# GpSimd waits for the layernorms' shift before it rotates k

### Which function is being tuned?

```python
def _layernorm(x, axis=-1, eps=1e-05):
    m = jnp.mean(x, axis=axis, keepdims=True)
    v = jnp.var(x, axis=axis, keepdims=True)
    return (x - m) / jnp.sqrt(v + eps)

# cross attention
q = (x @ Wq).reshape(b, n, N_HEADS, HEAD_DIM)
k, v = jnp.split(ctx @ Wkv, 2, axis=-1)
q = apply_axial_rope(q, pos_map)
k = apply_axial_rope(k, ctx_pos_map)
logits = jnp.einsum('bqhd,bkhd->bhqk', q, k) * scale
w = jax.nn.softmax(logits, axis=-1)
attn = jnp.einsum('bhqk,bkhd->bqhd', w, v)
...
x = x + _L0_xattn_ref(_layernorm(x, axis=-1), ...)
x = x + _L0_ffn_ref(_layernorm(x, axis=-1), ...)
```

### What does the change do?

One wait is added on GpSimd, between the operation that makes `rstd` and the first rotation of k in each of the 16 beats. It is met when VectorE has signalled the `shift` of the same beat.

```diff
                 if "L" in on or "M" in on:
                     deviations(i, slice(0 if "L" in on else 1, 2 if "M" in on else 1))
                 if "A" in on:
+
+                    pool.wait_ge(shift_ready, i + 2)
                     pool.wait_ge(k_in, i + 1)
                     reached(pool, kT_done, i)
                     rotate(i, k_sb, k_cos, k_sin, k_rot, kparts_ready, k_ready)
```

### What does the profiler show before the change?

One profiled execution on the slowest core, in us unless ns is written; L12 is line 12 of the kernel. 1 busy time (PEld: TensorE's weight loads), 2 busy tenths in 40 slices (PEclk: granted clock), 3 DMA queues, 4 the chain that ended last, 5 costly groups with the idle time before them and its releaser, 6 DMA issues.

```text
span 505.9 us, 14808 instructions
## 1 busy us (share of the span) xinstructions
PE 396.5 (78%) x4202; PEld 295.7 (58%) x4202; DVE 315.1 (62%) x1113; ACT 259.3 (51%) x775; POOL 240.0 (47%) x318
## 2 busy tenths in 40 slices
PE   7899989899989898887767877887778778777200
PEld 6577767676767666665656555555555555555100
DVE  4656877877977888888734444444444444444087
ACT  5566765546756666644305555555455555555100
POOL 4533466636666666652560444444444444444400
PEclk8899978959978999999859999999999999999755
DMA  7999744414444111110227776667777766555299
GB/s 194 346 336 336 236 169 152 172 47 159 163 167 161 39 45 47 43 54 23 76 86 198 238 210 209 193 208 215 210 210 218 195 195 188 160 158 151 79 415 361
DMA packets 68144, 89.31 MB, mean 177 GB/s; under 512 B 10741, under 2 KB 60680, under 8 KB 67088
## 3 DMA queue, kind: packets, MB, share of 16 engines
q1 hardware_dynamic: 54944, 64.69, 42.9%
q0 software_dynamic: 7680, 16.93, 9.2%
q10 hardware_dynamic: 5488, 7.28, 4.0%
HBM read 57.07 MB, written 35.98 MB: 184 GB/s over the span
## 4 chain that ended last, share of the span: by engine, by line
PE 30%; SPq 24%; issue 22%; DVE 11%; DMA 4%; POOL 4%; ACT 3%; another core or an unknown queue 1%; POOLq 0%; ACTq 0%; DVEq 0%
PE bank L1100 22%; SPq L386 15%; PE bank L1137 5%; SPq L375 4%; PE bank L1109 4%; SPq L287 3%; POOL rows_d L444 2%; DVE gu_sb L1076 2%; DMA gu_sb<-res_d 1%; DVE gu_sb L1084 1%; POOL rstd L429 1%; SPq L85 1%; DVE gu_sb L1080 1%; ACT xh L529 1%; DVE shift L868 1%
## 5 line engine op out<-in xcount | busy, mean ns | idle before, releaser
L1100 PE MATMUL bank<-shared 128*64 128x18 f32 (+2 forms) x2304 | 154.7, 297 | 0.7 <-issue 0.5
L500 POOL DMA_INDIRECT res_d<-shared x96 | 94.1, 980 | 118.0 <-ACT shared L687 103.4
L1100 PEld LDWEIGHTS bank<-shared 128*64 128x64 f32 (+1 forms) x2304 | 113.6, 141 | 30.0 <-issue 17.8
L444 POOL DMA_INDIRECT rows_d<-rows,slot_i x64 | 63.5, 992 | 66.3 <-DVE slot_i L939 49.2
L1054 DVE SCALAR_TENSOR_TENSOR hid<-bank,shared,silu 128x96 f32<-128x96 f32 x96 | 30.5, 318 | 85.5 <-ACT silu L680 66.2
L1109 PE MATMUL bank<-const,shared 128*128 128x128 f32 x288 | 54.0, 298 | 34.0 <-DMA shared<-rows_d 27.5
L673 ACT COPY shared<-gu_sb 128x384 f32 x96 | 48.5, 507 | 30.3 <-issue 15.3
L1109 PEld LDWEIGHTS bank<-const,shared 128*128 128x128 f32 x288 | 30.7, 145 | 56.4 <-issue 54.4
L519 ACT ACTIVATE shared<-bank 128x512 f32<-128x512 f32 x64 | 38.3, 599 | 46.6 <-PE bank L1137 42.5
L1042 DVE COPY shared<-bank 128x256 f32<-128x256 f32 x96 | 36.2, 419 | 32.9 <-PE bank L1109 23.3
L680 ACT ACTIVATE silu<-bank 128x96 f32<-128x96 f32 x96 | 23.7, 247 | 64.3 <-remote 57.8
(11 more groups left out here) (168 smaller groups left out, 609.4 us busy)
## 6 DMA issues: line engine op xcount, KB each, us to landing
shared<-in_w SPq DMA_DIRECT2D x192, 96.0 KB
rows_d<-blank SPq DMA_DIRECT2D x8, 1560.0 KB, 14.4
shared<-rows_d SPq DMA_DIRECT2D x48, 260.0 KB
gu_sb<-in_gu SPq DMA_DIRECT2D x8, 1536.0 KB
gu_sb<-res_d SPq DMA_DIRECT2D x8, 512.0 KB, 12.2
gu_sb<-res_d ACTq DMA_DIRECT2D x8, 512.0 KB, 12.3
out<-gu_sb ACTq DMA_DIRECT2D x8, 256.0 KB, 8.4
x_all<-in_x SPq DMA_DIRECT2D x1, 1792.0 KB, 10.4
```

Of the source, the lines that this page charges most:

```text
L444: g.indirect_dma_start(rows_d, bass.IndirectOffsetOnAxis(ap=slot_i[:, q, k:k + 1], axis=0), rows[:, q, k, :], None).then_inc(scattered[q], 16)
L500: g.indirect_dma_start(res_d, bass.IndirectOffsetOnAxis(ap=xb[:, u // 2, u % 2, COL_DEST:COL_DEST + 1].bitcast(I32), axis=0), yb[:, u % NB ...
L1100: return t.matmul(out, lhsT, rhs, start=start, stop=stop)
```

### How long did it take before?

| | |
|---|---|
| median of 3 runs | 507.7 us (505.98 to 525.13) |
| the profiled execution's own time | 507.95 us |
| its span | 505.9 us |
| busy: PE, VectorE (DVE), ScalarE (ACT), GpSimd (POOL) | 78%, 62%, 51%, 47% |
| mean granted clock of TensorE | 0.916 |
| chain that ended last: PE, SP's queue, issue, DVE | 30%, 24%, 22%, 11% |

### What was predicted before the run?

The first phase was taken to be bound by a chain of waits mostly through TensorE, the second phase untouched. 507.7 us less 2.2 us of shift's hold-up on the path gave 505.5 us, range 502.5 to 509.0.

### What happened to the run time?

The kernel now needs 1.9% less time.

The first ten runs of each kernel have medians of 509.18 us (498.66 to 526.02) for the changed kernel and 511.37 us (505.98 to 525.13) for the kernel before. The comparison leaves out runs that are over 1.5% above the same kernel's fastest, so it keeps those of the changed kernel up to 506.1 us and those of the one before up to 513.6 us. It gives a ratio of 0.981, with a 95% interval of 0.974 to 0.988. By this count the changed kernel is 1.9% faster, by the medians 0.4%. How much of the 1.9% is the work of the change is what the experiments are about.

The account below looks back on a forecast made before the run.

Parts of the forecast that it names:

- the one that was named: First phase: GpSimd's rotation of k starts 0.06 us before VectorE's shift, which takes 0.61 us instead of about 0.15 us.
- The 2.2 us that were forecast: First phase: part of the 3.1 us that overlap costs shift in six beats, counted as lying on the path.
- the two engines hold each other up: First phase: GpSimd's rotation of k and VectorE's shift delay each other; shift ends 0.07 us behind that rotation.
- the starting number: The time of the kernel before, 507.7 us, from which the gain of 2.2 us was subtracted.
- the rotation starts 0.25 us later and has some microseconds of slack: GpSimd's rotation of k, put behind shift, starts about 0.25 us later, with slack before TensorE turns k.
- The rival of the prediction: GpSimd's loop closes late beats: 0.3 us of waiting in each of 16 passed on, 4.8 us, 512.5 us; no chance given.
- the normalisation starts 0.46 us sooner, in six beats: ScalarE's normalisation starts 0.46 us sooner once shift goes first and takes 0.15 us; overlap costs 3.1 us in six beats.
- the beats that had been counted as free: First-phase beats where shift is already done when k arrives; the prediction said nothing moves there.

### Why was the prediction wrong?

The forecast was 505.5 us from 507.7 us, a gain of 0.4%, within 502.5 to 509.0 us. Measured were medians of 509.2 us for the changed kernel and 511.4 us for the kernel before, and a ratio of 0.981.

**The main cause of the gain is the one that was named.** Before the change, GpSimd started to rotate k 0.06 us before VectorE started `shift`, and VectorE's operation of 0.16 us was held back until GpSimd's had ended, 0.61 us in all. With the wait it takes 0.16 us in each of the 21 beats that were traced at full clock, and the beat falls from 13.67 to 13.54 us. To compare times, each kernel's runs were set against the time that TensorE spent at its lower clock in them, and kernels are compared at equal clock on the same chip. With the same wait behind the rotation of k the hold-up stays and nothing is gained (0.0 +- 1.2 us against the kernel before). With a wait on GpSimd's own result in front of the rotation the hold-up goes, the rotation starts 0.20 us earlier than with the wait for `shift`, and 4.8 +- 1.0 us are gained. The change itself is worth 3.2 +- 1.3 us on that chip and 2.4 +- 1.2 us on another, 0.5 to 0.6%. The 2.2 us that were forecast lie within both.

The forecast also said that the two engines hold each other up. Only one is held: GpSimd's first operation took 0.60 us beside a held-up `shift` and 0.61 us without one.

The Trainium skill, "SBUF — State Buffer", section "Who interferes with whom", says that VectorE and GpSimd share one pair of ports, and that an operation of VectorE with two SBUF inputs contends with a GpSimd operation that reads SBUF; the one that came second waits in full. By that rule `shift`, which reads `mv` and `rstd`, should end with GpSimd's first operation; the trace agrees, at 141.94 against 141.87 us. In another beat of the kernel before `shift` took 1.30 us and ended 0.01 us behind GpSimd's third operation, so the wait can go on past the first.

**The step that failed is the starting number and how far a run may stand from it.** The prediction took 507.7 us, a median of three, and allowed 3.0 us below and 3.5 us above its forecast. The time of this kernel moves with TensorE's granted clock: over 47 runs of before the mean clock of a run lies between 0.863 and 0.950 and the time between 497.5 and 531.9 us, 0.33 us for each us at the lower level. The changed kernel spreads nearly as far, from 498.7 to 526.0 us. Its profiled run took 510.18 us at a clock of 0.911, and another 498.66 us at 0.936. Its first ten runs have a mean clock of 0.907, where the profiled run of before that goes with the 507.7 us has 0.916. At 0.33 us for each us that is an estimated 3.0 us, enough to carry the median over the upper bound. Two later sets of the same kernel have medians of 503.6 us, within the range, and 500.8 us, below it.

**That the medians of the first ten runs differ by 2.2 us, just as forecast, is luck.** In the two later sets the medians of the same two kernels differ by 9.4 and 7.4 us.

**Most of the 1.9% is very probably the clock too.** Of the changed kernel's first 13 runs, profiled ones included, the six under 506.1 us had a mean clock of 0.924, against 0.914 for all its 31 runs, and no run of before had been under 505.98 us by then. Later runs of before went down to 497.47 us. On two further sets of runs the same two kernels compare as 0.990 (0.975 to 1.005) and 0.995 (0.988 to 1.003). The change is worth 0.5 to 0.6% at equal clock; the rest of the first ratio was not found again. The clocks of the ten runs of before in that first ratio are not on record, so this share isn't shown run by run.

**That the rotation starts 0.25 us later and has some microseconds of slack is right for k only.** It started 0.49 us behind the start of `shift`, 0.55 us later than in a held-up beat, and no wait of TensorE for k stands in the traces of the changed kernel's beats 5 to 15. The rotation of q follows on the same engine and ends at 4.86 us. With a start at 1.10 us, when GpSimd waited for VectorE's second maximum instead, it ended at 5.51 us, TensorE waited 0.95 us for it, and the whole gain per beat was gone (13.71 us). The rival of the prediction, in which each wait of GpSimd is passed on whole, so begins to be true some way beyond the wait that was added. It is not what happened here.

**That the normalisation starts 0.46 us sooner, in six beats, is a second step that failed, in two ways.** In the held-up beats it started 0.32 to 0.45 us sooner (0.74 us behind the start of `shift` before, 0.42 or 0.29 us after), but only 0.13 us of a beat came back, since the rotation now holds up VectorE's small cast for 0.25 us, and the subtraction behind the cast moves from 1.26 to 1.11 us only. Against this, the beats that had been counted as free were not. There the cast took 0.48 to 0.57 us in the kernel before, so each of the beats gains its 0.13 us, not one in two. Eleven beats give an estimated 1.4 us. So the size of the forecast came out near the measured one by a sum whose parts were both wrong.

The rest of the gain isn't accounted for beat by beat. Two places where the hold-up costs more are known. Beat 15 took 13.42 to 14.25 us in three profiles with the hold-up and 13.18 to 13.19 us in the two of the changed kernel in which it ran at full clock. A beat with 10.2 us at the lower clock and the one behind it took 29.5 to 29.6 us together in the kernel before, 30.4 to 30.6 us where `shift` was held up 0.93 us (with the wait behind the rotation of k), and 29.5 us in the changed kernel.

### What carries over to other kernels?

A short operation of VectorE on the path can be held up by GpSimd at a moment set by chance: read its minimum and maximum, not its mean, and look for a maximum that ends with an operation of the other engine. A wait that lets it go first pays, but ask which short operation the other engine will meet next, and how much later its own last result may come. Where the runs of one kernel spread over 7% of its time with their granted clock (497.5 to 531.9 us here), compare kernels at equal clock and on the same chip, or beats at full clock in two traces. The ratio of the best runs claimed 1.9% here, and the change is worth 0.5 to 0.6%.

### What did the runs show of the hardware that was not expected?

The falls of the granted clock don't come at any place in a beat. Each fall in beats 5 to 15, over the eight profiles, came 1.6 to 8 us behind the start of a `shift`, and all but one within 4.2 us. In the three profiles with the hold-up there were nine falls, all in the 18 beats in which `shift` took over 0.5 us and none in the other 15. In the five profiles without it there were five falls in 55 beats. The runs of the two kernels with the hold-up have a mean clock of 0.910 (53 runs), the three without it 0.919 (55 runs), a difference of 0.009 +- 0.007. Most of that is the kernel in which the rotation of k starts latest, 1.10 us behind `shift` (0.933, and 0.016 +- 0.009 above before on the same chip). In beats 6 to 14 TensorE idles 0.58 to 0.86 us there in front of the normalised tile, against 0.33 to 1.28 us in the changed kernel at full clock, mostly 0.9 us, and 1.2 to 2.1 us in the held-up beats of before up to beat 14. That the longer idle time brings the falls on is not shown by this. Between the changed kernel and the one before, the difference of the clocks is 0.003 +- 0.009 over all runs, 0.019 +- 0.015 on one chip and -0.002 +- 0.015 on another. Whether the added wait brings clock besides its gain at equal clock is left open.

Once lower, the clock stayed low for 20.4 us in one stretch, with TensorE busy in all of it. The Trainium skill, "TensorE: Matmul & The Clock Gate", section "Part 1: The HAM clock gate (the "warmup" mystery)", names 1.2 and 2.4 GHz as the two levels; the granted clock of 0.50 in that stretch and 1.00 in others agrees.
